# Two-layer adaLN network on one core: attention output, norms and weight splits done block by block, expert stage re-sequenced

## The edit

- First layer, second norm: done in blocks of four tiles. Blocks 0 and 1 go ahead of the first feed-forward matmul, the rows of blocks 2 and 3 follow inside the first feed-forward iterations. The splits of `w1`, `w2`, `h1` move from ScalarE and later VectorE work to one place on VectorE ahead of its wait for the spectral attention's output.
- Second layer, first norm: tiles 0 to 11 are normalised before the last block of the feed-forward part ends, tiles 12 to 15 after it. The first five key and query stacks get their second part from VectorE instead of GpSimd.
- Second attention: the residual and the modulation of `h` are folded into `x` and `z` by GpSimd early in the attention, `fc` is multiplied by its gate beforehand, and three of the four blocks of the output are turned and multiplied in the last 20 steps, in the place of matmuls that only kept TensorE busy. The norm behind it is in two parts (12 and 4 tiles), and the router starts block by block.
- Router and experts: the gates and the bias sums move behind the slots, into and behind the expert loop; the gates are applied to the rows read back at the end instead of to each expert's output. The weights of the first three expert tiles load before the end of the scatter is waited for, one DMA per tile brings both weights, five buffers instead of three or four, and 8 matmuls without a reader stand where 30 stood.

The core of the diff:

```diff
+            def expert_weights(i):
+                e = sp.value_load(expert[0:1, i:i + 1], min_val=0, max_val=EXP - 1)
+                if i > 4:
+                    sp.wait_ge(sem.ey_ready, i - 4)
+                sp.dma_start(w[:, i % 5, :, :], experts[:, :, bass.ds(e * FF, FF)]).then_inc(w_in[i % 5], 16)
+            def rows_in(i):
+                r = sp.value_load(place[0:1, i:i + 1], min_val=0, max_val=8 * EXP)
+                if i > 4:
+                    sp.wait_ge(sem.scaled, i - 4)
+                sp.dma_start(gz[:, i % 5, :, :], pairs[bass.ds(r * P, P), :, :]).then_inc(read_in[i % 5], 16)
...
+            for i in range(3):
+                expert_weights(i)
             sp.wait_ge(sem.sent, 16 * 2 * NT)
             for i in range(TILES):
-                e = sp.value_load(expert[0:1, i:i + 1], min_val=0, max_val=EXP - 1)
-                r = sp.value_load(place[0:1, i:i + 1], min_val=0, max_val=8 * EXP)
-                if i > 3:
-                    sp.wait_ge(sem.scaled, 2 * (i - 3))
-                sp.dma_start(gz[:, i % 4, :, :], pairs[bass.ds(r * P, P), :, :]).then_inc(read_in[i % 4], 16)
...
+            pool.wait_ge(sem.vec, 19)
+            pool.tensor_scalar(diag[:, 2, :], ident, gv[:, 2:3], None, ALU.mult).then_inc(sem.diag_ready, 1)
+            pool.tensor_tensor(hcol[:, 0:1], gv[:, 2:3], cv[:, 2:3], ALU.mult).then_inc(sem.vec, 1)
+            pool.tensor_tensor(hcol[:, 1:2], gv[:, 2:3], modv[:, 6:7], ALU.mult).then_inc(sem.vec, 1)
+            pool.wait_ge(sem.vec, 21)
+            pool.tensor_scalar(diag[:, 3, :], ident, hcol[:, 0:1], None, ALU.mult).then_inc(sem.diag_ready, 1)
+            pool.tensor_tensor(hcol[:, 1:2], hcol[:, 1:2], fcbg[:, 0:1], ALU.add).then_inc(sem.vec, 1)
+            pool.wait_ge(sem.vec, 22)
+            pool.tensor_scalar(diag[:, 4, :], ident, hcol[:, 1:2], None, ALU.mult).then_inc(sem.diag_ready, 1)
+            pool.wait_ge(sem.hT_second, 2)
...
-            for n in range(early):
-                stack(n)
+            pool.wait_ge(sem.x2_ready, TB)
+            pool.memset(V[:, :, :], 0.0).then_inc(sem.v_ones, 1)
+            pool.wait_ge(sem.v_ones, 1)
+            pool.memset(V[:, :, :].rearrange("p t (h w) -> p t h w", w=VW)[:, :, :, D1:D1 + 1], 1.0).then_inc(sem.v_ones, 1)
+            pool.wait_ge(sem.kq_done, early)
             for part_ in range(2 * LEAD):
...
+            pool.tensor_tensor(fcg[:, :], aw["fc"], gb[:, 2, :], ALU.mult).then_inc(sem.gains_made, 1)
+            pool.wait_ge(sem.ln_z, rows_made(2, 15))
+            pool.wait_ge(sem.zT_ready, TB * 2)
+            for b in range(TB):
+                part_z, xt = z[:, 4 * b:4 * b + 4, :], x[:, 4 * b:4 * b + 4, :]
+                pool.tensor_tensor(part_z, part_z, wide(gb[:, 3, :], [P, 4, P], 1), ALU.mult).then_inc(sem.z_scaled, 1)
+                pool.tensor_tensor(xt, xt, wide(gb[:, 4, :], [P, 4, P], 1), ALU.add).then_inc(sem.z_scaled, 1)
+                pool.wait_ge(sem.z_scaled, 2 * b + 2)
+                pool.tensor_tensor(xt, xt, part_z, ALU.add).then_inc(sem.x_biased, 1)
...
+            pool.wait_ge(sem.moe_in, 48)
+            pool.tensor_copy(rw1_[0][:, :], mw["rw1"]).then_inc(sem.weight_split, 1)
+            pool.wait_ge(sem.weight_split, 3)
+            pool.tensor_tensor(rw1_[1][:, :], mw["rw1"], rw1_[0][:, :].bitcast(F32), ALU.subtract).then_inc(sem.weight_split, 1)
...
+                pool.wait_ge(sem.hT_first, TB + b + 1)
+                block = slice(512 * b, 512 * b + 512)
+                pool.tensor_tensor(hT1[1][:, block], hT[:, block], hT1[0][:, block].bitcast(F32), ALU.subtract) \
+                    .then_inc(sem.hT_second, 1)
...
-            for n in range(2):
-                act.wait_ge(sem.bcast_ready, 2)
-                act.activation(gb[:, n, :], ps[:, 7, n * P:n * P + P], ACT.Copy).then_inc(sem.bcast_copied, 1)
             act.activation(idle_s[:, 0:1], cw["ones"][:, 0:1], ACT.Sqrt).then_inc(sem.tables, 1)
             ln_std(1)
-            act.wait_ge(sem.ffn_in, 16)
-            act.wait_ge(sem.x1_ready, TB)
-            act.activation(w1_[0][:, 0, :], fw["w1"], ACT.Copy).then_inc(sem.w_first, 1)
-            act.activation(w1_[0][:, 1, :], fw["w2"], ACT.Copy).then_inc(sem.w_first, 1)
-            act.activation(h1_[0][:, :], fw["h1"], ACT.Copy).then_inc(sem.w_first, 1)
-            ln_out(1)
+            ln_std(1, 4)
+            ln_out(1, 0)
+            ln_out(1, 1)
             act.activation(idle_s[:, 1:2], cw["ones"][:, 0:1], ACT.Tanh).then_inc(sem.tables, 1)
             act.wait_ge(sem.vec, 19)
...
+            def ffn_c(tb, then=None):
                 for ob in range(FB):
+                    if ob == 2 and then:
+                        then()
                     act.wait_ge(sem.h_ready, 8 * tb + 4 + ob + 1)
                     act.activation(act_c[:, ob, :], bank(4 + ob % 2), ACT.Gelu, scale=fw["hs2"][:, ob:ob + 1]) \
                        .then_inc(sem.hb_free, 1)
             ffn_gates(0)
+            act.wait_ge(sem.bcast_ready, 5)
+            act.activation(gb[:, 0:4, :], ps[:, 7, :].rearrange("p (n d) -> p n d", n=4), ACT.Copy).then_inc(sem.bcast_copied, 1)
+            act.activation(gb[:, 4, :], ps[:, 6, 0:P], ACT.Copy).then_inc(sem.bcast_copied, 1)
             ffn_b(0)
+            ln_std(1, 8)
+            ln_std(1, 12)
             ffn_gates(1)
             ffn_c(0)
+            ln_out(1, 2)
+            ln_out(1, 3)
             with act.Fori(1, TB - 1) as tb:
                 ffn_b(tb)
                 ffn_gates(tb + 1)
                 ffn_c(tb)
             ffn_b(TB - 1)
-            ffn_c(TB - 1)
+            ffn_c(TB - 1, lambda: ln_std(2))
             act.activation(idle_s[:, 2:3], cw["ones"][:, 0:1], ACT.Sqrt).then_inc(sem.tables, 1)
-            ln_std(2)
-            ln_out(2)
-            act.activation(idle_s[:, 3:4], cw["ones"][:, 0:1], ACT.Exp).then_inc(sem.tables, 1)
+            for b in range(3):
+                ln_out(2, b)
+            ln_std(2, 12)
             act.wait_ge(sem.attn_in, 16)
             def stack(n):
...
                     act.wait_ge(sem.kq_done, n - 3)
                 act.activation(hi[:, n % 4, :], bank(item_bank("stack", n)), ACT.Identity, bias=(kb_lo, qb_lo)[kq][:, hg:hg + 1],
                                scale=cw[("lo_k", "lo_q")[kq]]).then_inc(sem.kq_hi, 1)
-                act.activation(full[:, n % 4, :], bank(item_bank("stack", n)), ACT.Identity,
...
-            for n in range(early):
+            for n in range(3):
                 stack(n)
-            act.wait_ge(sem.kq_done, early)
-            act.activation(Qb[:, 0, :], Qs[:, 0, 0:512].bitcast(F32), ACT.Copy).then_inc(sem.first_filled, 1)
+            ln_out(2, 3)
+            for n in range(3, early):
+                stack(n)
+            act.activation(idle_s[:, 3:4], cw["ones"][:, 0:1], ACT.Exp).then_inc(sem.tables, 1)
             for part_ in range(2 * LEAD):
                 for kind, n in between(part_):
...
+            modulated(0)
+            modulated(1)
+            relu(0, 0)
+            relu(0, 1)
+            ln_std(3, 12)
+            relu(0, 2)
+            relu(0, 3)
+            modulated(2)
+            modulated(3)
+            for tb in range(1, TB):
                 for fb in range(FB):
-                    act.wait_ge(sem.rh_ready, 4 * tb + fb + 1)
...
+            for b in range(2):
+                z_transposes(1, b)
             pe.wait_ge(sem.x1_ready, TB)
-            for n in range(2):
-                pe.matmul(ps[:, 7, n * P:n * P + P], cw["ones"], diag[:, n, :], start=True, stop=True) \
-                  .then_inc(sem.bcast_ready, 1)
...
-            pe.wait_ge(sem.hT_second, TB)
-            pe.wait_ge(sem.w_second, 2)
+            pe.wait_ge(sem.hT_second, 1)
+            pe.wait_ge(sem.w_second, 3)
             ffn_up(0)
-            pe.wait_ge(sem.w_second, 3)
+            pe.wait_ge(sem.diag_ready, 4)
+            for n in range(5):
+                pe.matmul(ps[:, 7 - n // 4, n % 4 * P:n % 4 * P + P], cw["ones"], diag[:, n, :], start=True, stop=True) \
+                  .then_inc(sem.bcast_ready, 1)
+            pe.wait_ge(sem.hT_ready, 2)
             ffn_hidden(0, 0)
+            pe.wait_ge(sem.hT_second, 2)
             ffn_up(1)
             pe.wait_ge(sem.weight_split, 2)
             ffn_hidden(0, 1)
+            pe.wait_ge(sem.bcast_copied, 2)
+            z_transposes(1, 2)
+            z_transposes(1, 3)
+            pe.wait_ge(sem.hT_second, TB)
             with pe.Fori(1, TB - 1) as tb:
                 ffn_hidden(tb, 0)
                 ffn_down(tb - 1)
...
+            def heads(b):
+                if 0 < b < 3:
+                    pe.wait_ge(sem.oT_copied, b)
+                elif b == 3:
+                    pe.wait_ge(sem.bank_read, reads[-1])
+                for i in range(4):
+                    last = pe.transpose(ps[:, first_turn, i * P:i * P + P], z[:, 4 * b + i, :], ident)
+                last.then_inc(sem.oT_ready, 1)
+            def fc(b):
```

(161 more changed lines are left out.)

518 lines of the change are left out of this document (258 added, 260 removed).

## The computation

```python
h = _layernorm(x) * (1 + ca) + sa            # layer 0
x = x + ga * spectral_block(h)               # rfft, attention on low bins, conv on high bins, irfft
h = _layernorm(x) * (1 + cb) + sb
x = x + gb * ffn(h)                          # w1, w2 (128->512), h1, h2 (512->512), w3 (512->128), fp32
h = _layernorm(x) * (1 + ca) + sa            # layer 1, its own modulation
x = x + ga * (attention(h) @ fc_w + fc_b + h)  # 16 heads of width 8, 2048 x 2048, softmax
h = _layernorm(x) * (1 + cb) + sb
score = relu(h @ rw1 + rb1) @ rw2 + rb2      # router, top 2 of 8 experts
out = sum over the two experts of gate * (relu(h @ W1[e] + b1[e]) @ W2[e] + b2[e])
x = x + gb * out
```

## Where the time went without the edit

| stretch of the profiled span (us) | what runs | PE busy | DVE busy | ACT busy | PE clock |
|---|---|---|---|---|---|
| 110.0 to 123.0 | start of the first feed-forward part | 10.18 | 8.06 | 6.84 | 1.00 |
| 123.0 to 242.0 | first feed-forward part | 115.27 | 42.95 | 47.59 | 1.00 |
| 242.0 to 263.4 | first norm of layer 1, first keys and queries | 18.15 | 7.25 | 11.90 | 0.84 |
| 263.4 to 322.0 | maxima ahead of the attention | 54.93 | 50.39 | 41.86 | 0.99 |
| 893.0 to 930.0 | last steps of the attention | 36.53 | 0.55 | 33.90 | 1.00 |
| 930.0 to 960.5 | attention output, second norm of layer 1 | 18.30 | 17.23 | 13.58 | 0.87 |
| 960.5 to 1011.5 | router and slots | 46.99 | 19.44 | 12.35 | 0.63 |
| 1011.5 to 1037.6 | bias sums, 30 matmuls, loads | 22.18 | 7.85 | 3.85 | 0.62 |
| 1037.6 to 1125.0 | 23 expert tiles | 83.61 | 49.03 | 55.58 | 1.00 |
| 1125.0 to 1142.9 | last results out, read back, added, stored | 0.00 | 5.90 | 0.00 | 0.55 |

### Its profile

The page is one execution under the profiler, slowest core; times in us unless marked ns, Lnnn a source line. Parts: engine busy times, 40 slices in busy tenths (PEclk is TensorE's granted clock), DMA queues, the critical chain, the costliest instruction groups (busy, mean ns, idle before and its releaser), DMA issues.

```text
span 1142.9 us, 21275 instructions
## 1 busy us (share of the span) xinstructions
PE 1043.2 (91%) x8448; PEld 565.2 (49%) x8448; DVE 824.7 (72%) x1185; ACT 799.1 (70%) x1537; POOL 153.6 (13%) x200
## 2 busy tenths in 40 slices
PE   3878999989989999999999999999999986979993
PEld 3543788853433333333333333333333344968993
DVE  4748633336879999999999999999999014444553
ACT  2654543347679999999989999999999965105661
POOL 1002000007420000000000000000000001372552
PEclk9898999989979999999999999999999997659997
DMA  7000000000000000000000000000000000016774
GB/s 283 1 1 0 1 1 1 0 1 1 1 2 2 21 11 30 30 27 5 30 31 30 1 31 30 30 2 31 2 3 1 2 1 1 25 53 171 201 206 144
DMA packets 24001, 41.23 MB, mean 36 GB/s; under 512 B 6460, under 2 KB 13759, under 8 KB 23520
## 3 DMA queue, kind: packets, MB, share of 16 engines
q1 hardware_dynamic: 21120, 32.86, 9.1%
q0 software_dynamic: 2496, 4.27, 1.1%
q10 hardware_dynamic: 288, 2.76, 0.6%
HBM read 25.39 MB, written 15.15 MB: 35 GB/s over the span
## 4 chain that ended last, share of the span: by engine, by line
DVE 44%; PE 23%; ACT 2%; issue 1%; DMA 1%; SPq 0%; POOLq 0%; POOL 0%; DVEq 0%
DVE mx L1505 42%; PE ps L1066 4%; PE ps L1038 4%; PE ps L1241 3%; PE ps L920 2%; PE ps L1159 2%; PE ps L921 1%; PE ps L922 1%; PE ps L1214 1%; PE ps L1016 1%; PE ps L1007 1%; PE ps L1190 1%; DMA yin<-yk 1%; PE ps L1173 0%; ACT probs L692 0%
## 5 line engine op out<-in xcount | busy, mean ns | idle before, releaser
L1505 DVE TENSOR_REDUCE mx<-ps 128x2 f32<-128x1024 f32 x512 | 586.4, 1216 | 33.5 <-PE ps L1007 33.4
L692 ACT ACTIVATE probs<-ps 128x512 f32<-128x512 f32 x1024 | 540.2, 598 | 50.9 <-PE ps L1066 42.7
L1066 PE MATMUL ps<-Qb,Ks 32*128 32x512 f32 x1024 | 328.3, 498 | 0.4 <-ACT probs L692 0.3
L1038 PE MATMUL ps<-probs,V 128*16 128x256 f32 x4096 | 320.9, 386 | 7.1 <-ACT U L686 7.1
L1007 PE MATMUL ps<-Ks,Qb 32*128 32x512 f32 x1024 | 256.3, 499 | 1.3 <-DVE mx L1505 0.7
L1066 PEld LDWEIGHTS ps<-Qb,Ks 32*128 32x128 f32 x1024 | 150.1, 183 | 213.8 <-issue 118.8
L1038 PEld LDWEIGHTS ps<-probs,V 128*16 128x16 f32 x4096 | 67.2, 94 | 134.3 <-issue 78.5
L1007 PEld LDWEIGHTS ps<-Ks,Qb 32*128 32x128 f32 x1024 | 95.5, 183 | 34.5 <-DVE mx L1505 18.2
L449 POOL TENSOR_SCALAR mhi<-mn 128x16 fp32r<-128x16 f32 x16 | 4.1, 255 | 439.9 <-DVE mn L1513 409.1
L773 ACT ACTIVATE eh<-ps,b 128x256 f32<-128x256 f32 x92 | 36.0, 477 | 28.7 <-PE ps L922 28.7
L1472 DVE TENSOR_TENSOR act_b<-bf,act_b 128x512 fp32r<-128x512 f32 x16 | 11.1, 693 | 58.8 <-ACT bf L631 58.8
(11 more groups left out here) (289 smaller groups left out, 1339.4 us busy)
## 6 DMA issues: line engine op xcount, KB each, us to landing
w<-moe_in SPq DMA_DIRECT2D x46, 256.0 KB, 3.1
buf<-zeros SPq DMA_DIRECT2D x11, 792.0 KB, 3.4
gz<-buf SPq DMA_DIRECT2D x23, 132.0 KB, 2.6
FW<-ffn_in SPq DMA_DIRECT2D x1, 2824.5 KB, 12.4
yin<-yk SPq DMA_DIRECT2D x4, 512.0 KB, 5.7
SW<-spectral_in ACTq DMA_DIRECT2D x1, 1479.5 KB, 9.3
DW<-mods_in ACTq DMA_DIRECT2D x1, 1219.0 KB, 5.9
x<-x_in SPq DMA_DIRECT2D x4, 256.0 KB, 10.8
```

The lines of the kernel that those rows point to most:

```text
L692: act.activation(probs[:, 4 * (s % 4) + g, :], score(n), ACT.Exp, scale=SCALE1) \
L1038: last = pe.matmul(ps[32 * g:32 * g + VW, 6, queries], V[:, kt, col:col + VW], probs[:, 4 * (s % 4) + g, queries], start=(kt == 0 and half ...
L1066: pe.matmul(score(n), Ks[rows, hg, kt * P:kt * P + P], Qb[rows, hg, :], start=True, stop=True).then_inc(sem.st_ready, 1)
L1505: dve.tensor_reduce(mx[:, k // 16 % 2, k % 16 // 4, k % 4, 2 * pair:2 * pair + 2], ps[:, at:at + 2, :], AX, ALU.max).then_inc(sem.bank_rea ...
```

## Measured

The kernel now needs 2.5% less time.

The changed kernel took 1116.19 us (median of eight runs, 1111.56 to 1121.1) against 1144.32 us for the kernel before, timed beside it in eight runs: a ratio of 0.9754 with a 95% interval of 0.9731 to 0.9778, 28 us less. The profiled execution took 1112.8 us with a span of 1111.0 us, so the trace shows 32 us of difference and lies at the quick end of the runs.

The account below looks back on a forecast made before the run. The prediction took three seams where one engine waits for another as the places of gain: 8 first layer, 10 layer change, 30.5 behind the attention, minus 6 given back, 42.5 us less, 1103 us, range 1086 to 1121.

Parts of the forecast that it names:

- The seam behind the attention: From the attention's last outputs to the expert loop: router, first scatter and gap together 30.5 us less.
- the gap at its end: Between the scatter's end and the expert loop, 10.6 us: loses the weights' load and 30 matmuls, 4 us less.
- First layer: First residual add to first feed-forward matmul: 13.5 us less from 23.5, 5.5 given back, net 8 us less.
- the give-back: First layer's feed-forward part: the other two blocks' rows, square roots and modulation return as bubbles, plus 5.5 us.
- Layer change: Last statistics to first matmul of the maxima: about 9.5 us instead of 19.4, so 10 us less.
- Given back: Three costs at the expert loop's start, the end and the attention's steps: 2.5, 2.5 and 1, 6 us in all.
- Gates at the end: Kernel's end: gates applied to the rows read back cost 2.5 us.
- A start of the expert loop at half clock: Expert loop's start: a cold TensorE costs 2.5 us.
- Waits in the attention's last steps: Second attention's last steps: steps that wait for turned heads cost 1 us.
- The case that the prediction feared: Last 20 attention steps and router: waits cause half clock, costing 37 us; front gives nothing, 1152 us; slower given 0.03.

## Looking back

### Why the prediction was right, and which of its terms were off

**What made the kernel faster.** The main cause is the chain behind the second attention. The router's first matmul starts 7.2 us behind the attention's last output instead of 29.0, and the first of 32 scatters 18.0 us behind that instead of 24.8; from the attention's last output to the expert loop the profiled executions took 106.2 us before and 76.2 after, 30 of the 32 us that separate them. Undone one at a time, with the rest of the change in place: making the last norm whole and the router wait for all four blocks brought 1129.8 us (13.6 above the changed kernel's 1116.2), TensorE's old order of router, scores and places 1123.9 (7.7 above), layer 1's first norm done whole 1119.9 (3.7), turning the heads only behind the attention 1118.9 (2.7), and the first layer's norm done whole 1116.1 (0). These medians add up to 27.6 of the 28 us; the ratios to the kernel before, which each series timed beside it, give 15.1, 6.1, 1.3, 1.1 and -1.6 us, 22 in all. Single undoings need not add up, so the near agreement with 28 may be chance; each carries 4 to 6 us of uncertainty, so the first two are clear and the last three are small or nothing. The share of the product with `fc` in token order, which takes away the turning back, and of the early weight loads was not isolated.

**The seam behind the attention: right, but for the gap at its end.** The prediction forecast 21.5 us less to the router, 5 less to the first scatter, an unchanged scatter of about 42 us, and 4 less in the gap between the scatters and the expert loop. The trace shows 21.8, 6.8, 41.3 against 40.8, and 1.9. The reason for the second was half right: the prediction named the scores of one block and the gates. With TensorE's old order of router, scores and places alone put back, and the gates still out, the first scatter came 26.8 us behind the router's first matmul, so the order carries it. The gates had not been waited for: in the kernel before VectorE had them done at 977.7 us and then idled 5.8 us for TensorE's places. The granted clock in this stretch rose as well, from 0.71 to 0.88, and what it gave is inside the 6.8 us.

**First layer: this step failed.** The second norm of layer 0 was done block by block so that the feed-forward part could start early. The start came 14.8 us earlier, about as forecast (13.5). The prediction gave back 5.5 us for it and booked 8 us of gain; the part gave back all of it, ending at 242.8 us against 242.6. The term that was mis-sized is the give-back, 15.0 us. With this norm done whole the part started 12.4 us later, ended at the same 242.8 us, and the kernel took 1116.1 us. The traces name where it went: TensorE stood 3.7 us behind two square roots whose tables were loaded between the first gelus and the second gates. It stood 3.6 us for the rows of blocks 2 and 3: VectorE had these rows at 136.6 us, but TensorE turned them only behind block 0's last hidden matmuls, at 141.0, and ScalarE modulated them behind that and behind the last gelu of block 0. The granted clock fell to half behind both stops, and once more at 108.0 us without such a stop (three 10 us windows at 0.83, some 5 us of full-speed work by estimate). The run with the norm whole flatters the blocks: there one VectorE subtraction ahead of the part took 4.98 instead of 0.69 us beside GpSimd's split of `h2`, so a whole norm without that clash could have started about 4 us earlier still. With the two square roots moved ahead, the first stop shrank to 0.9 us and one of 3.6 us appeared at the first up-projection, so the stop was set by the work of the two blocks and only partly by the table loads. Each load took 1.28 us on ScalarE, and the square root behind the first one started 0.01 us after it. The Trainium skill, ScalarE: Activation LUTs, "What ACT_TABLE_LOAD costs", gives about 1283 ns for the load, with which the trace agrees, and adds 1380 ns of drain, of which this trace shows nothing.

A little more came from VectorE: its 128x512 subtraction took 2.53 us beside GpSimd's 4.59 us split of `h2`, and 0.69 us elsewhere, and the matmuls that wait for such subtractions ended their last stop 12.3 us behind the part's first matmul (10.8 before); how much of these 1.4 us is the subtraction's, no run shows. The Trainium skill, GPSIMD Engine Reference, section "Specifications", says that GpSimd shares its SBUF interfaces with VectorE, with contention where a VectorE instruction has two SBUF inputs, as this one has; the trace agrees.

**Layer change: right in kind, too large.** From the last statistics of layer 0 to the first matmul of the maxima, with the norm in two parts, 10 us less were forecast and 6.5 measured (12.9 for 19.4 us). With this norm whole, the stretch from the last scaling to the first matmul of the maxima went from 14.4 back to 20.2 us (20.9 before), so the two parts carry nearly all of it, and the second parts of the first keys and queries, which moved from GpSimd to VectorE, little. One VectorE operation of 0.17 us took 2.24 us there while GpSimd cleared `V`, which accounts for 2 us of the shortfall of 3.5 by the trace; no run tests it.

**Given back: one of three right in size.** Gates at the end were to cost 2.5 us, and the end took 2.3 longer; TensorE has 6.8 us of work there now too, most of it the bias sums, where it had none before, so the gates' own share is not isolated. A start of the expert loop at half clock was to cost 2.5. It did not come: the clock was 1.00 in the loop's first 10 us, and the loop was 2.5 us shorter instead, for a reason that no run isolates. Waits in the attention's last steps were to cost 1. The steps grew by 6.4 us, and not by waits: TensorE was idle for 0.8 of these 77.3 us, and for 1.0 of 70.9 before. With the turned heads and products taken out again the steps took 70.9 us. TensorE had no idle time there to fill, and the work that went in took longer than the matmuls that it replaced.

The sum was 42.5 us less and the measurement 28. In the profiled executions the difference is 31.9, so 10.6 us are missing there: 8.2 in the first layer, 3.5 at the layer change, 3.5 over the maxima and the attention (5.4 too little in the last steps, 1.9 gained ahead of them) and 2.6 from the first scatter to the expert loop. Against them stand 5.1 us more than forecast in the loop and the end, and 2.1 up to the first scatter. That the total came inside the range of 1086 to 1121 us is thus luck in part: without these 7.2 us on the good side, which were not foreseen, the kernel would have taken about 1123 us (an estimate, 1116.2 + 7.2). The other 3.9 us lie between the profiled executions and the medians: the changed kernel's had a mean clock of 0.965 and took 1112.8 us, while its ten executions went from 0.965 and 1111.6 to 0.954 and 1121.1 us. The case that the prediction feared, half clock over the last 20 steps of the attention, did not come: their clock stayed at 1.00.

### What to carry to other kernels

Look for the longest serial chain behind a stage, here 32 DMA issues 1.28 us apart, and bring forward the first item that starts it; the order in which a shared engine interleaves blocks can be worth more than the operations that are removed. Starting a stage early can be worth nothing, as it was here for the first feed-forward part, where the later blocks' preparation has to go through the same engines inside it: compare the end of that stage and not its start. Where an engine has no idle time, exchanging its filler for real work still costs what the real work is longer and waits.

### What the runs showed of the hardware

- The granted TensorE clock fell to half behind both stops of 3.6 us and more in the feed-forward part, and a third time with stops of only 0.9 and 1.0 us ahead of it: three 10 us windows had a mean of 0.83, and those between and behind them 1.00. A matmul of 512 columns took 0.39 us in the flow, 0.79 just behind such a stop and 0.63 in the flow at half clock.
- Some VectorE operations took much longer beside GpSimd ones: a 128x512 subtraction 2.53 us, and 4.98 in the run with the norm whole, instead of 0.69, beside a two-input subtraction of GpSimd; a 128x4 operation 2.24 us instead of 0.17 beside a clearing of `V`. Each ended when GpSimd's operation did or up to 0.6 us later (103.44 for 102.89, 107.47 for 106.93, 247.79 for 247.76 us). VectorE operations with an input from PSUM kept their 0.68 to 0.75 us beside the same GpSimd subtraction.
- The changed kernel's runs spread over 9.5 us, most of it in step with their mean granted clock (0.965 for the fastest, 0.954 for the slowest); the kernel before spread over 2.5 us beside it and over 8 us in a later series.
